# Graph layer on one core: value reports on the sync queue, row transfers on ScalarE's queue

## The diff under test

- The sync queue, which had loaded the mixer's rows and stored x1, now waits in the message stage for each landed pair and reports it.
- GpSimd no longer reports; before it issues pair u it waits until pair u - 8 was reported, since a semaphore serves every eighth pair.
- ScalarE's queue loads the mixer's rows of block c at the start of block c, and stores x1 of block c - 2 after the sums of block c.

```diff
--- before.py
+++ after.py
@@ -33,7 +33,6 @@
 AROWS = 4
 PAIRS = 8
 WPAIRS = 32
-BEHIND = 3
 LAG = 5
 NXI = 6
 LOGLAG = 2
@@ -464,29 +463,10 @@
 
             eng.wait_ge(S["wo_psum"], 2 * G)
             eng.wait_ge(S["attn_ready"], G)
-            def hold(sem_, value):
-
-                eng.wait_ge(sem_, value)
-                eng.sem_inc(S["sp_passed"], 1)
-
-            def load_xm(t):
-                hold(S["xm_back"], 16 * t)
-                eng.dma_start(xmb[0:P, bass.ds(t % 4, 1), :].rearrange("p a n -> p (a n)"), rows(xm_tab, t)).then_inc(S["xm_back"], 16)
-
-            def store_x1(t):
-                hold(S["x1_ready"], t + 1)
-                hold(S["x1_kept"], 16 * t)
-                eng.dma_start(rows(out, t), acc[:, bass.ds(t % AROWS, 1), :].rearrange("p a n -> p (a n)")).then_inc(S["x1_kept"], 16)
-
-            for t in range(4):
-                load_xm(t)
-            for t in range(3):
-                store_x1(t)
-            with eng.Fori(4, T) as t:
-                hold(S["x1_ready"], t - 3)
-                load_xm(t)
-                store_x1(t - 1)
-            store_x1(T - 1)
+
+            for u in range(ET // 2):
+                eng.wait_ge(gathered[u % PAIRS], 32 * (u // PAIRS + 1))
+                eng.sem_inc(S["vals_ready"], 2)
 
             eng.wait_ge(S["block_summed"], T)
             eng.wait_ge(S["acc_free"], T + 2)
@@ -588,17 +568,11 @@
                                            in_offset=bass.IndirectOffsetOnAxis(ap=src_i[:, 2 * u + s:2 * u + s + 1], axis=0))\
                         .then_inc(gathered[u % PAIRS], 16)
 
-            def report(u):
-                eng.wait_ge(gathered[u % PAIRS], 32 * (u // PAIRS + 1))
-                eng.sem_inc(S["vals_ready"], 2)
-
             for u in range(ET // 2):
                 eng.wait_ge(S["tile_free"], 2 * u + 2)
+                if u >= PAIRS:
+                    eng.wait_ge(S["vals_ready"], 2 * (u - PAIRS) + 2)
                 gather_pair(u)
-                if u >= BEHIND:
-                    report(u - BEHIND)
-            for u in range(ET // 2 - BEHIND, ET // 2):
-                report(u)
 
 
             eng.wait_ge(S["x1_kept"], 16 * T)
@@ -1135,11 +1109,28 @@
                 if isinstance(c, int) and c >= T - 4:
                     copy_xn2(c)
 
+            def load_xm(t):
+                if not isinstance(t, int) or t >= 4:
+                    act.wait_ge(S["x1_ready"], t - 3)
+                if not isinstance(t, int) or t >= 1:
+                    act.wait_ge(S["xm_back"], 16 * t)
+                act.dma_start(xmb[0:P, bass.ds(t % 4, 1), :].rearrange("p a n -> p (a n)"), rows(xm_tab, t)).then_inc(S["xm_back"], 16)
+
+            def store_x1(t):
+                act.wait_ge(S["x1_ready"], t + 1)
+                if not isinstance(t, int) or t >= 1:
+                    act.wait_ge(S["x1_kept"], 16 * t)
+                act.dma_start(rows(out, t), acc[:, bass.ds(t % AROWS, 1), :].rearrange("p a n -> p (a n)")).then_inc(S["x1_kept"], 16)
+
+            for b in range(2):
+                act.wait_ge(xm_out[b], 16 * (G // 2 + 1 - b))
+
             def onehots_and_sums(c, lo, hi):
+                load_xm(c)
                 block_onehots(c, lo, hi)
                 copy_sums(c, hi)
 
-            staggered(act, lambda c: pairs_of(mybir.EngineType.Activation, c), onehots_and_sums, ((0, None), (2, deviation2), (4, last_xn2)))
+            staggered(act, lambda c: pairs_of(mybir.EngineType.Activation, c), onehots_and_sums, ((0, None), (2, store_x1), (2, deviation2), (4, last_xn2)))
 
             def trip(i):
                 for s in range(2):
```

## The computation

```python
xn = layernorm(x)
e = leaky_relu(el[src] + er[dst])            # (E, 8)
exp_e = exp(e - segment_max(e, dst)[dst])
a = exp_e / segment_sum(exp_e, dst)[dst]
msg = feat_v[src] * a[:, :, None]            # feat_v = xn @ W_val + b_val, (N, 8, 64)
rst = segment_sum(msg, dst, N)               # (N, 512)
x1 = x + rst + linear_attention(xn)
out = x1 + routed_experts(layernorm(x1))     # Sinkhorn gates, top 1/8 of the nodes per expert
```

## The kernel as it stood

| | before |
|---|---|
| time, median of 3 runs | 3214.61 us (3210.32 to 3220.28) |
| profiled execution: its own time, span | 3208.4 us, 3206.6 us |
| TensorE matmul busy | 2565.9 us (80%) |
| GpSimd busy | 2233.6 us (70%) |
| VectorE busy | 1616.3 us (50%) |
| ScalarE busy | 993.6 us (31%) |
| message stage, first to last gather's start | 1531.9 to 2790.4 us |
| mean granted TensorE clock | 0.913 of full speed |

### One profiled run, no edit

How to read it: one execution, slowest core, us unless ns; L and a number is a source line. 1 busy time by engine, 2 the same in 40 slices (tenths; PEclk the granted TensorE clock), 3 DMA queues, 4 the chain that set the end, 5 groups by cost and what they waited for, 6 DMA issues and landing times.

```text
span 3206.6 us, 47573 instructions
## 1 busy us (share of the span) xinstructions
PE 2565.9 (80%) x10455; PEld 1781.6 (56%) x10456; DVE 1616.3 (50%) x2925; ACT 993.6 (31%) x2564; POOL 2233.6 (70%) x1846
## 2 busy tenths in 40 slices
PE   4749999999999978884586677777888888834998
PEld 2437776667766754442354455565667676623443
DVE  5702222222222248788854555555666667767232
ACT  1302222222222210002354454544556556600111
POOL 6287777777777777787777777777777777600454
PEclk9979999999999999996699998888989989956999
DMA  5341111111111123331466677777777777730111
GB/s 152 114 111 33 29 29 29 32 29 29 29 29 31 30 75 97 97 99 40 132 173 173 174 183 180 174 179 191 189 186 199 198 195 200 184 111 0 44 51 38
DMA packets 276650, 342.28 MB, mean 107 GB/s; under 512 B 164903, under 2 KB 184078, under 8 KB 276468
## 3 DMA queue, kind: packets, MB, share of 16 engines
q0 software_dynamic: 218592, 227.11, 31.2%
q1 hardware_dynamic: 52189, 97.76, 9.4%
q10 hardware_dynamic: 5812, 16.77, 1.6%
HBM read 286.69 MB, written 55.25 MB: 107 GB/s over the span
## 4 chain that ended last, share of the span: by engine, by line
PE 46%; DMA 18%; DVE 14%; issue 9%; POOL 8%; DVEq 3%; ACTq 1%; SPq 0%; ACT 0%; POOLq 0%
PE ps L633 44%; DMA R<-val_tab,src_i 10%; POOL R L587 8%; DMA work<-in_x_dram 5%; DMA xm_tab<-work 2%; DVE work L1322 1%; DMA tb<-tb 1%; DVEq L241 1%; DVEq L1438 1%; DVE R L1438 1%; DVE work L1532 1%; PE ps L920 1%; DVE R L1387 0%; DVE R L1475 0%; DVE work L1478 0%
## 5 line engine op out<-in xcount | busy, mean ns | idle before, releaser
L633 PE MATMUL ps<-R,work 125*125 (+3 forms) x5240 | 1659.9, 471 | 260.1 <-DVE R L1438 211.3
L633 PEld LDWEIGHTS ps<-R,work 125*125 125x125 f32 (+2 forms) x5240 | 984.5, 195 | 841.2 <-issue 710.9
L545 POOL DMA_INDIRECT R<-el_tab,src_i x800 | 1004.2, 1255 | 339.1 <-issue 339.1
L587 POOL DMA_INDIRECT R<-val_tab,src_i x800 | 985.2, 1231 | 283.2 <-issue 197.5
L1438 DVE TENSOR_TENSOR R<-R,ps (+1 forms) x800 | 520.8, 692 | 139.1 <-DVE ps L1427 130.0
L1096 ACT ACTIVATE work<-work 125x125 f32<-125x125 f32 x900 | 277.7, 309 | 492.0 <-PE ps L633 466.2
L633 PE MATMUL ps<-work,R 128*128 128x250 f32 x1600 | 358.5, 382 | 49.1 <-DVE work L1262 49.1
L1093 ACT ACTIVATE work<-work,negdst 125x125 f32<-125x125 f32 x900 | 353.5, 393 | 66.6 <-issue 38.4
L633 PEld LDWEIGHTS ps<-work,R 128*128 128x128 f32 x1600 | 308.2, 194 | 86.1 <-issue 49.2
L1427 DVE COPY ps<-R (+1 forms) x401 | 70.0, 175 | 289.2 <-POOLq L593 221.1
L1274 DVE TENSOR_TENSOR R<-ps,R 125x512 f32<-125x512 f32 x50 | 34.6, 692 | 354.0 <-PE ps L633 354.0
(11 more groups left out here) (251 smaller groups left out, 2164.7 us busy)
## 6 DMA issues: line engine op xcount, KB each, us to landing
work<-in_x_dram SPq DMA_DIRECT2D x50, 500.0 KB
R<-el_tab,src_i POOLq DMA_INDIRECT x800
R<-val_tab,src_i POOLq DMA_INDIRECT x800, 5.7
val_tab<-R SPq DMA_DIRECT2D x50, 253.9 KB
work<-R SPq DMA_DIRECT2D x25, 500.0 KB
xm_tab<-work ACTq DMA_DIRECT2D x25, 500.0 KB
work<-xm_tab SPq DMA_DIRECT2D x50, 250.0 KB
out_dram<-R SPq DMA_DIRECT2D x50, 250.0 KB
```

The costliest lines, as they stand in the source:

```text
L545: eng.indirect_dma_start(out=ELP[:, g, c, :], out_offset=None, in_=el_tab[:, :], in_offset=bass.IndirectOffsetOnAxis(ap=src_i[:, t:t + 1], ...
L587: eng.indirect_dma_start(out=ring[:, slot, :], out_offset=None, in_=val_tab[:, :], in_offset=bass.IndirectOffsetOnAxis(ap=src_i[:, 2 * u + ...
L633: return pe.matmul(o, l, r, start=start, stop=stop)
```

## On the chip

New time over old: 0.9945, so faster.

The changed kernel takes 3191.88 us (median of 23 runs, 3184.88 to 3199.26), the kernel before, timed beside it, 3210.53 us (23 runs, 3195.49 to 3226.6). The ratio is 0.9945, 95% interval 0.9932 to 0.9957: faster by 0.55%, about 18 us.

What follows compares the result with a forecast made beforehand. The prediction took GpSimd's gathers to pace the message stage, about 1.51 us each, 1,208 us for 800. Its terms summed as 3214.6 - 17 - 3 + 4 = 3199 us, range 3180 to 3219.

Steps and rivals of the forecast that it cites:

- the three of the prediction: Message stage: the prediction took three gather pairs to be in flight before the change and eight after it.
- The floor: Message stage, GpSimd: 1.21 us a gather plus 0.30 us gap, about 1.51 us, 1,208 us for 800.
- Waits for landings: GpSimd's waits on the gather's own DMA, message stage: 17 us beyond 0.30 us a time, to go nearly whole.
- Waits for a ring slot: GpSimd's waits on TensorE freeing a slot, message stage: 11 us beyond 0.30 us a time, 3 us to go.
- The reason given: Ring slots, message stage: values reported on landing let consumers run further ahead, so slot waits shrink by a few us.
- The waits put down to issue: GpSimd in the message stage: 608 waits, 15 us beyond 0.30 us a time, predicted to stay.
- ScalarE's transfers: Block boundaries, message stage: over 100 transfers, about 28 us to issue; a few us return as slot waits, counted +4.
- The sum: Whole kernel: 3214.6 - 17 - 3 + 4 = 3199 us.
- The way to the other side: Message stage: ScalarE's issues cost about 0.7 us a block, 35 us new slot waits, 3232 us; chance of slower 0.10.

## Looking back

### Why the prediction was right, and where its terms were off

**The main cause.** The kernel is faster because GpSimd no longer stops to wait for its own gathers. A gather costs GpSimd 1.21 us and a gap of 0.30 us, and 800 of them set the length of the message stage. Before, it issued pair u and then waited for pair u - 3 to land before it went on, when three further pairs, 6 x 1.51 = 9.1 us, lay behind that pair's issue. (So four pairs could be in flight, not the three of the prediction.) At a block's end two 250 KB transfers (a load of the mixer's rows, a store of x1) make gathers land up to 12.3 us after their issue, and GpSimd stood still in 28 waits for 31 us beyond the bare gaps. After the change one such wait of 1.0 us is left, where the ring first fills, and the stage went from 1258.5 to 1229.4 us. Two runs show this from both sides. With the reports left on GpSimd, the transfers left on the sync queue and the one number changed from three to five pairs behind, the kernel took 3187.8 us against 3207.7, ratio 0.9933 (0.9920 to 0.9946): the whole gain. With the change in place but only four pairs allowed in flight it took 3212.4 us, ratio 1.0011 (1.0000 to 1.0022): no gain.

**The floor** of about 1.51 us a gather, and the claim that taking the report away saves nothing per gather, were right. In the changed kernel GpSimd is busy 160.1 of 200 us over long stretches, which is 1.21 in 1.51, and the kernel that still reports from GpSimd, five behind, has the same stage, 1227.9 us. The stage stays 21 us above 800 x 1.51 = 1,208 us, for the most part because some gathers take up to 1.7 us, which makes the mean 1.23 and not 1.21 us.

**Waits for landings, 17 us, nearly all to go:** right as to those that the trace names so. They fell from 49.4 us in 107 times to 33.8 us in 111 times, of which 33 us are the bare gaps.

**Waits for a ring slot, 11 us, of which 3 to go:** this is the term that was mis-sized. They fell by 9.3 us, from 10.7 to 1.4 us beyond the gaps, because all but the first, where the ring fills, were not waits for the ring. The trace named TensorE as the releaser of the other five as well, though the ring had room. The counts show it: when the wait of 3.39 us ended at 2633.17 us, GpSimd had issued 700 gathers and VectorE had taken up 690 of them, in a ring of 32 slots. Where the trace holds the landing of the pair to be reported, for two of the five, it came 0.9 us before GpSimd went on, just as in the waits named DMA. The reason given, that earlier reports would let the consumers run ahead in the ring, fell with it: later reports (five behind) removed the same waits, earlier ones (on landing, four pairs in flight) did not bring the gain. The waits put down to issue, which were to stay, lost some 4 us as well: 197.5 us in 608 times became 193.2 us in 607. Ten of them were of over 0.35 us and held 4 us beyond the gaps; after the change there was none.

**ScalarE's transfers, +4 us as slot waits in the late blocks:** about the right size in the times, at the wrong place. Inside the stage TensorE's idle behind ScalarE's one-hots rose from 6.0 to 22.9 us, and GpSimd, which sets the pace, felt none of it. The cost came behind the last message. There ScalarE issues a store only when the one before it has landed, and the square root of the same block comes after the store, so ScalarE idled 5.15 and 7.86 us. The way from the last message to the gate balancing grew from 18.9 to 28.3 us. With the last two stores moved to the sync queue it was 18.9 us again, and the kernel took 3187.2 us, ratio 0.9936 (0.9919 to 0.9953), which is not clear of the changed kernel's 0.9945. With the transfers moved to ScalarE and nothing else changed the kernel took 3212.3 us, ratio 1.0015 (1.0006 to 1.0025), so the cost in the medians is nearer 5 us than 9. Why the medians show less than the traces is open; in the trace of that last run the stage was 9.4 us shorter than before, with one trace of each.

**The sum.** Forecast were 17 + 3 - 4 = 16 us less; the comparison of the medians shows 0.55%, about 18 us. In the two traces it came out close by luck, because two errors went against each other: GpSimd's waits beyond the gaps fell by 30 us (31.3 to 1.0) and not by 20, and the way behind the stage grew by 11.5 us (9.4 and 2.1), where the prediction had 4 us inside the stage. The medians bear both errors out less: reporting five pairs behind, without the longer tail, saved 20 us, and the transfers cost 3 to 5 us. The 31 us may be high for the kernel before, too: in the traces of the two kernels that again waited with four pairs in flight such waits held 25.5 and 23.5 us. What stays wrong either way is the reason given for the slot waits and the place given for ScalarE's cost.

**The way to the other side,** ScalarE's issues keeping TensorE from catching up, 3232 us, did not come. An issue took 0.28 us at the median, and ScalarE's waits for TensorE fell from 455.9 to 371.2 us in the stage, while 75.3 us of idle time before the first one-hot behind a load, named after the load, stand in their place: for the most part it used time that it had to spare.

**Why the landings were late.** With both transfers of a block's end cut to an eighth and the reports three behind, no gather took more than 6.7 us to land and the stage was 1229.0 us. So the row transfers made them late. The Trainium skill states what fits this in "DMA: Bandwidth & Descriptors", section "Issuing engines are not separate DMA queues": transfers started by ScalarE, the sync engine or GpSimd run on the same 16 engines and interleave. By that, this case's trace agrees: moving the transfers from the sync queue to ScalarE's left the landings about as they were (12.2 us at most after, 12.3 before). The Trainium skill's "DMA: Bandwidth & Descriptors" also advises, in its section "Rules for kernel authors", to issue a transfer early and to wait on its semaphore late. Three pairs behind was not late enough here, five was.

### What to carry to other kernels

An engine that both issues transfers and waits for their landing should let more of them fly than its slowest landing needs: divide the largest landing time, not the median, by the time between issues. Here that is an estimate of 12.3 / 1.51, or 8 gathers, 4 pairs; one of the runs had a landing of 13.6 us, which makes it 9 gathers. Waiting three pairs behind lost time and five did not; four pairs behind was not run. Look first for the constant that sets this before moving work between queues: here one number gave the whole gain, and the moved transfers added a tail. Keep chained stores (each waits for the landing of the one before) off the queue of an engine whose work the last blocks wait for, and check a wait's named releaser against the counts of what was issued and consumed.

### What was not expected of the hardware

Two transfers of 250 KB at a block's end raised the largest landing time of gathers in flight from 6.7 us, where they moved an eighth of the bytes, to 12.3 us. The last 250 KB stores of the changed kernel, each issued on the landing of the one before, took 5.6 us (2785.31 to 2790.91) and 8.6 us (2790.91 to 2799.55).
